# An adaLN transformer block on eight cores: the shift moves into the biases, and the work is dealt out anew

### What does this kernel compute?

```python
mod = (_silu(c) @ wmod).reshape(2, 6, 1, -1)
sa, ca, ga, sb, cb, gb = (mod[:, i] for i in range(6))
ga = (2 * (ga >= 0) - 1) * jnp.maximum(jnp.abs(ga), 0.25)      # gb likewise
h = _layernorm(x) * (1 + ca) + sa                              # x: (2, 2048, 256)
x = x + ga * attention(h)
h = _layernorm(x) * (1 + cb) + sb
x = x + gb * ffn(h)

def attention(x):
    q, k, v = split_heads(x @ W_qkv + b_qkv)                   # 16 heads of 16
    attn = where(mask, q @ k.T * scale, -inf)                  # keys 0, 1, 2, 4, ... 1024 tokens back
    return merge_heads(softmax(attn) @ v) @ W_proj + b_proj

def ffn(x):
    # base and shared low-rank branch, and the 2 best of 6 routed low-rank branches
    return x @ base_W.T + base_b + shared(x) + routed(x)
```

### Which lines change?

- The shift of the first norm leaves the transposed tokens: hT_hi and hT_lo hold only the scaled values. TensorE multiplies the shift with the weights (bias_columns), and the result is added to the projection's biases (biases). ScalarE's second pass over the transposed tokens (hT_whole) is gone; VectorE multiplies and subtracts in one instruction (hT_rest).
- Of the high parts, ScalarE makes four blocks and VectorE two; normalisation of slots 1 and 3 changes engines between ScalarE and VectorE, and VectorE makes the high part of the query weights.
- The scores of both halves come in one stretch on TensorE, with less value projection between them. GpSimd makes 12 of 24 score products (before 10) and 5 of 12 probability products of each half (before 4 and a presum of two, which is dropped).
- The gates are computed earlier; GpSimd's scaling of wproj stands between the score and the probability products, that of wbase and wup ahead of the second norm.
- The identity (circ) is loaded on ScalarE's queue, the query weights on SyncE's.

```diff
-QK_P = [(0, 3), (0, 7), (1, 8), (0, 8), (0, 9), (0, 10), (0, 11), (1, 9), (1, 10), (1, 11)]
+QK_P = [(0, 3), (0, 7), (1, 3), (1, 7), (0, 8), (0, 9), (0, 10), (1, 8), (0, 11), (1, 9), (1, 10), (1, 11)]
 QK_V = [(h, k) for h in range(PARTS) for ks in V_ROUNDS for k in ks if (h, k) not in QK_P]
 
-PV_ORDER = [[0, 8, 1, 2, 3, 9, 4, 5, 6, 11, 7], [0, 8, 1, 2, 9, 3, 4, 5, 6, 11, 7]]
-PRESUMMED = [9, 10]
-PV_V = list(range(NV))
-PV_P = list(range(NV, ND))
+PV_ORDER = [[0, 8, 9, 1, 10, 2, 3, 11, 4, 5, 6, 7], [0, 8, 1, 2, 9, 3, 4, 10, 5, 6, 11, 7]]
+PV_V = list(range(1, NV))
+PV_P = [0] + list(range(NV, ND))
...
+BY_ACT = [0, 3]
+BY_DVE = [1, 2]
+HI_V = [(2, 1), (1, 1)]
+HI_A = [(2, 0), (1, 0), (0, 0), (0, 1)]
+WARM = 20
...
                 first, n = LN_SLOTS[i]
                 sp.dma_start(xs[:, first:first + n, :], x_v[:, first:first + n, :]).then_inc(ld_x[i], 16)
 
+            def load_weights(n):
+                sp.dma_start(wqkv_sb[:, :, n * D:(n + 1) * D], wqkv_v[:, :, n * D:(n + 1) * D]).then_inc(ld_w[n], 16)
+
             load_x(0)
             load_x(1)
-            sp.dma_start(circ_sb[:, 0:P], circ[:, 0:P]).then_inc(ld_ident, 16)
             sp.dma_start(bqkv_sb[:, :], bqkv).then_inc(ld_bias, 16)
             load_x(2)
-            sp.dma_start(wqkv_sb[:, :, 2 * D:3 * D], wqkv_v[:, :, 2 * D:3 * D]).then_inc(ld_w[2], 16)
+            load_weights(0)
             load_x(3)
+            load_weights(2)
             sp.dma_start(wmodT_sb[:, :, :], wmodT.rearrange("(c p) n -> p c n", p=P)).then_inc(ld_modT, 16)
             for dst, src in ((circ_sb[:, P:2 * P], circ[:, P:2 * P]), (sel_sb[:, :, :], sel), (mask_sb[:, :], mask),
                              (maskrow_sb[:, :, :], maskrow)):
...
             own_norm(0)
-            own_norm(1)
+            other_norm(1)
             weights_rest(SPLIT[0])
+            weights_rest(SPLIT[1])
             other_norm(2)
-            weights_rest(SPLIT[1])
             weights_rest(SPLIT[2])
-            other_norm(3)
+            own_norm(3)
             for h, k in QK_P:
                 qk_product(h, k)
-            pv_products(0, PV_P[:3])
-            presum(0)
-            pv_products(0, PV_P[3:])
-            pv_products(1, PV_P[:3])
             pool.wait_ge(gates_done, 1)
             pool.wait_ge(ld_scaled, 64)
             scale(wproj_sb[:, :, :], HALVES, 0)
-            presum(1)
             gated_bias()
             residual_bias(0)
-            pv_products(1, PV_P[3:])
+            pv_products(0, PV_P)
+            pv_products(1, PV_P)
             residual_bias(1)
-            second_norm(0)
             scale(wbase_sb[:, :, :], HALVES, 1)
             g_.tensor_tensor(wup_sb[:, :], wup_sb[:, :], gates[0:NG + 1, 1, :], ALU.mult).then_inc(scaled_done, 1)
+            second_norm(0)
             second_norm(1)
             second_norm(2)
...
-                for k in range(HALVES):
+                for k in [k for i, k in HI_A if i == g]:
                     act.wait_ge(hT_full, HALVES * GROUPS.index(g) + k + 1)
-                    s.activation(hT_hi[:, k, g * CW:(g + 1) * CW], pT[k][:, :], ACT.Identity,
-                                 bias=modT[:, 0, 0, k:k + 1], scale=modT[:, 0, 1, k:k + 1]).then_inc(hi_done, 1)
-
-            def hT_whole(g):
-
-                for k in range(HALVES):
-                    s.activation(pT[k][:, :], pT[k][:, :], ACT.Identity,
-                                 bias=modT[:, 0, 0, k:k + 1], scale=modT[:, 0, 1, k:k + 1]).then_inc(whole_done, 1)
+                    s.activation(hT_hi[:, k, g * CW:(g + 1) * CW], pT[k][:, :], ACT.Copy,
+                                 scale=modT[:, 0, 1, k:k + 1]).then_inc(hi_a, 1)
 
             def weights_hi(n):
 
                 act.wait_ge(ld_w[n], 16)
                 at = slice(n * D, (n + 1) * D)
-                s.activation(wqkv_hi[:, :, at], wqkv_sb[:, :, at], ACT.Copy).then_inc(whi_done, 1)
+                s.activation(wqkv_hi[:, :, at], wqkv_sb[:, :, at], ACT.Copy).then_inc(whi_a, 1)
...
                     .then_inc(loraT_done, 1)
 
             act.dma_start(cT_sb[:, :], cT).then_inc(ld_c, 16)
+            act.dma_start(circ_sb[:, 0:P], circ[:, 0:P]).then_inc(ld_ident, 16)
             act.dma_start(wmod_sb[:, :, :], wmod.rearrange("(k p) n -> p k n", p=P)).then_inc(ld_mod, 16)
-            load_weights(1)
-            load_weights(0)
+            act.dma_start(wqkv_sb[:, :, D:2 * D], wqkv_v[:, :, D:2 * D]).then_inc(ld_w[1], 16)
             act.wait_ge(ld_c, 16)
             s.activation(silu[:, 0, :], cT_sb[:, :], ACT.Exp, scale=-1.0).then_inc(expc_done, 1)
             normalise_own(0)
-            normalise_own(1)
             weights_hi(1)
             hT_part(2)
-            weights_hi(0)
-            hT_whole(2)
             weights_hi(2)
             keys_out(2)
             queries_copy()
             hT_part(1)
-            hT_whole(1)
             queries_biased()
             values_out(2, 0)
+            normalise_own(3)
             keys_out(1)
             hT_part(0)
-            hT_whole(0)
             values_out(2, 1)
             keys_out(0)
+            scores_out(0)
             values_out(1, 1)
-            scores_out(0)
+            gates_out()
+            exponentials(0)
+            scores_out(1)
             values_out(1, 0)
-            exponentials(0)
             values_out(0, 0)
-            scores_out(1)
             values_out(0, 1)
             exponentials(1)
-            gates_out()
             attention_out(0)
             attention_out(1)
             attention_out(2)
...
+                dve.wait_ge(rstd_done, BY_DVE.index(i) + 1)
+                normalise(i, xhat[:, first:first + n, :], xs[:, first:first + n, :], n).then_inc(xhat_v, 1)
 
             def negated_means(i):
                 n = LN_SLOTS[i][1]
                 dve.wait_ge(stats_done, i + 1)
                 v.tensor_scalar(nmean[:, i, 0:n], mv[:, i, 0:n, 0], -1.0, None, ALU.mult).then_inc(nmean_done, 1)
 
+            def hT_part(g):
+
+                dve.wait_ge(modT_done, 1)
+                for k in [k for i, k in HI_V if i == g]:
+                    dve.wait_ge(hT_full, HALVES * GROUPS.index(g) + k + 1)
+                    v.tensor_scalar(hT_hi[:, k, g * CW:(g + 1) * CW], pT[k][:, :], modT[:, 0, 1, k:k + 1], None,
+                                    ALU.mult).then_inc(hi_v, 1)
+
             def hT_rest(g):
 
                 for k in range(HALVES):
-                    dve.wait_ge(whole_done, HALVES * GROUPS.index(g) + k + 1)
+                    dve.wait_ge(*hi_ready(g, k))
                     at = slice(g * CW, (g + 1) * CW)
-                    v.tensor_tensor(hT_lo[:, k, at], pT[k][:, :], hT_hi[:, k, at], ALU.subtract).then_inc(lo_done, 1)
+                    v.scalar_tensor_tensor(hT_lo[:, k, at], pT[k][:, :], modT[:, 0, 1, k:k + 1],
+                                           hT_hi[:, k, at].bitcast(F32), ALU.mult, ALU.subtract).then_inc(lo_done, 1)
+
+            def weights_hi(n):
+
+                dve.wait_ge(ld_w[n], 16)
+                at = slice(n * D, (n + 1) * D)
+                v.tensor_copy(wqkv_hi[:, :, at], wqkv_sb[:, :, at]).then_inc(whi_v, 1)
+
+            def biases(i, first, last, src):
+                dve.wait_ge(bias_full, i)
+                dve.wait_ge(ld_bias, 16)
+                v.tensor_tensor(bias_sb[:, first:last], src[:, first:last], bqkv_sb[:, first:last], ALU.add)\
+                    .then_inc(bias_done, 1)
 
             def silu_column():
 
                     .then_inc(probs_done, 1)
 
             def pv_products(h, ks):
+                dve.wait_ge(val_read, value_fills(h, 0))
+                dve.wait_ge(shifted, h + 1)
...
                     v.tensor_tensor(prod[h][k][:, :].rearrange("p (a d) -> p a d", d=DH),
-                                    pr.unsqueeze(2).broadcast_to([P, PH, DH]), values_at(h, k), ALU.mult)\
-                        .then_inc(pvv_done, 1)
+                                    pK[h][:, k * PH:(k + 1) * PH].unsqueeze(2).broadcast_to([P, PH, DH]),
...
             def residual(i):
                 h, t, n = PIECES[i]
             negated_means(0)
             silu_column()
             stats_slots(1)
-            negated_means(1)
             silu_wide()
+            normalise_slots(1)
             shift_scale()
+            hT_part(2)
+            weights_hi(0)
             stats_slots(2)
             hT_rest(2)
+            biases(1, 0, 2 * HALVES, pB["QK"])
+            stats_slots(3)
+            negated_means(3)
             normalise_slots(2)
-            stats_slots(3)
             modulation_sums(0, 3)
-            normalise_slots(3)
+            hT_part(1)
             hT_rest(1)
             modulation_sums(3, MC)
-            qk_products(0, 0, 2)
+            qk_products(0, 0, 4)
+            gate_columns()
             hT_rest(0)
-            qk_products(0, 2, NV)
+            qk_products(0, 4, NV)
             qk_products(1, 0, NV)
-            gate_columns()
```

(133 more changed lines are left out.)

28 lines of the change are left out of this document (11 added, 17 removed).

### What does the profiler show before the change?

One profiled execution on the slowest core, in us unless ns is written; L12 is line 12 of the kernel. 1 busy time (PEld: TensorE's weight loads), 2 busy tenths in 40 slices (PEclk: granted clock), 3 DMA queues, 4 the chain that ended last, 5 costly groups with the idle time before them and its releaser, 6 DMA issues.

```text
span 82.2 us, 1362 instructions; the slowest of 8 cores (77.5 to 82.2 us)
## 1 busy us (share of the span) xinstructions
PE 72.5 (88%) x481; PEld 56.8 (69%) x482; DVE 60.1 (73%) x161; ACT 31.9 (39%) x59; POOL 41.8 (51%) x55
## 2 busy tenths in 40 slices
PE   4996797999992499999999999999999996989960
PEld 1331794788980389965877769978988994769830
DVE  1058015899989992899999673999997849689940
ACT  0603637916898059705052252400040041464110
POOL 2006460592499008904990059937999994430000
PEclk9999955589999655799999999999999999999999
DMA  1699999993141000000000000000000000000033
GB/s 15 167 200 258 293 299 284 345 300 117 54 109 28 0 8 0 0 0 4 0 8 0 0 0 0 0 0 8 0 0 4 0 0 0 0 0 8 4 128 128
DMA packets 5274, 5.69 MB, mean 69 GB/s; under 512 B 1161, under 2 KB 4370, under 8 KB 5266
## 3 DMA queue, kind: packets, MB, share of 16 engines
q1 hardware_dynamic: 4306, 4.54, 18.6%
q10 hardware_dynamic: 960, 1.05, 5.1%
HBM read 5.06 MB, written 0.52 MB: 68 GB/s over the span
## 4 chain that ended last, share of the span: by engine, by line
DVE 33%; POOL 19%; DMA 15%; PE 11%; issue 10%; ACT 6%; ACTq 2%; POOLq 1%; DVEq 0%
DMA wqkv_sb<-in_wqkv 15%; POOL prod L365 11%; DVE xhat L575 9%; DVE prod L655 9%; DVE hT_lo L599 3%; POOL xs L343 3%; DVE bn L567 2%; PE pQ L1049 2%; POOL rstd L314 2%; PE pA L906 2%; ACT hT_hi L435 2%; PE pQ L1062 2%; POOL prod L373 2%; ACT pA L441 2%; ACT keys_back L415 2%
## 5 line engine op out<-in xcount | busy, mean ns | idle before, releaser
L365 POOL TENSOR_TENSOR prod<-probs,vals 128x512 f32<-128x512 f32 x8 | 8.8, 1120 | 6.8 <-DVE probs L683 6.8
L358 POOL TENSOR_TENSOR prod<-queriesT,keys_back 128x512 f32<-128x512 f32 (+1 forms) x6 | 7.1, 1193 | 7.5 <-ACT keys_back L415 7.5
L697 DVE TENSOR_TENSOR prod<-pS,vals 128x512 f32<-128x512 f32 x15 | 9.1, 683 | 0.0
L655 DVE TENSOR_TENSOR prod<-pQ,keys_own 128x512 f32<-128x512 f32 x14 | 8.5, 680 | 0.0
L313 POOL TENSOR_TENSOR vareps<-mv,lnc 128x2 f32<-128x2 f32 (+2 forms) x7 | 1.4, 206 | 13.4 <-DVE mv L570 13.4
L567 DVE BATCH_NORM_STATS2 bn<-xs 128x6 f32<-128x256 f32 x12 | 4.3, 412 | 5.2 <-DMA xs<-in_x 5.2
L1006 PE MATMUL pQ<-circ_sb,prod 128*128 128x128 f32 x66 | 8.1, 274 | 0.0
L575 DVE TENSOR_SCALAR xhat<-xs,mv,rstd 128x256 f32<-128x256 f32 x8 | 7.3, 976 | 0.4 <-POOL rstd L314 0.4
L1006 PEld LDWEIGHTS pQ<-circ_sb,prod 128*128 128x128 f32 x66 | 7.4, 142 | 0.3 <-DVE prod L697 0.2
L840 PE MATMUL pS<-warm_sb 128*128 128x512 bf16 x16 | 6.3, 582 | 1.2 <-DVE warm_sb L785 1.2
L906 PE MATMUL pA<-hT_lo,wqkv_hi 128*128 128x512 f32 x12 | 4.2, 482 | 2.7 <-DVE hT_lo L599 2.7
(11 more groups left out here) (145 smaller groups left out, 179.7 us busy)
## 6 DMA issues: line engine op xcount, KB each, us to landing
xs<-in_x SPq DMA_DIRECT2D x2, 512.0 KB, 11.3
wmodT_sb<-in_wmodT SPq DMA_DIRECT2D x1, 1024.0 KB, 14.0
xs<-in_x SPq DMA_DIRECT2D x2, 256.0 KB, 5.0
wmod_sb<-in_wmod ACTq DMA_DIRECT2D x1, 512.0 KB, 7.3
wqkv_sb<-in_wqkv ACTq DMA_DIRECT2D x2, 256.0 KB, 10.3
wqkv_sb<-in_wqkv SPq DMA_DIRECT2D x1, 256.0 KB, 11.5
wproj_sb<-in_wproj SPq DMA_DIRECT2D x1, 256.0 KB
wbase_sb<-in_wbase SPq DMA_DIRECT2D x1, 256.0 KB
```

Of the source, the lines that this page charges most:

```text
L358: ins = g_.tensor_tensor(dst[:, :, a:b], queriesT[:, :, h * PW + a:h * PW + b], keys, ALU.mult)
L365: g_.tensor_tensor(prod[h][k][:, :].rearrange("p (a d) -> p a d", d=DH), probs[h][:, k, :].unsqueeze(2).broadcast_to([P, PH, DH]), values_ ...
L655: v.tensor_tensor(prod[h][k][:, :].rearrange("p (a t) -> p a t", a=HALVES), pQ[:, :, h * PW:(h + 1) * PW], keys, ALU.mult).then_inc(qkv_do ...
L697: v.tensor_tensor(prod[h][k][:, :].rearrange("p (a d) -> p a d", d=DH), pr.unsqueeze(2).broadcast_to([P, PH, DH]), values_at(h, k), ALU.mult)\
```

### What were the times without the change?

| | |
|---|---|
| time of the kernel | 84.26 us, median of 3 (83.92 to 84.29) |
| the profiled execution's own time | 83.95 us |
| its span on the slowest core | 82.2 us (cores: 77.5 to 82.2) |
| busy, share of the span | PE 72.5 us (88%), DVE 60.1 (73%), POOL 41.8 (51%), ACT 31.9 (39%) |
| chain that ended last, by engine | DVE 33%, POOL 19%, DMA 15%, PE 11%, issue 10%, ACT 6% |
| idle ahead of POOL's probability products | 6.8 us in 2 waits, for DVE's probs |
| idle ahead of POOL's products with keys_back | 7.5 us in 2 waits, for ACT's keys_back |

### What was predicted before the run?

The prediction took VectorE to bound the middle of the kernel. From 84.26 us it took 1.1 us for the earlier residual sum and 1.2 us at the end, giving 82.0 us, rounded, with a range from 80.3 to 84.0.

### Faster or slower?

The kernel now needs 11.3% more time.

| | before | changed |
|---|---|---|
| time, median of 4 | 84.09 us (82.76 to 84.29) | 93.13 us (92.36 to 95.65) |
| ratio, 95% interval | | 1.113 (1.074 to 1.153) |
| profiled execution, its span | 83.95 us, 82.2 us | 93.19 us, 91.0 us |
| busy: PE, DVE, ACT, POOL | 72.5, 60.1, 31.9, 41.8 us | 79.5, 56.3, 26.1, 43.6 us |
| chain that ended last | DVE 33%, POOL 19%, DMA 15%, PE 11% | PE 66%, DVE 14%, DMA 10%, POOL 0% |

The kernel became 9 us slower, about 11%, where 82.0 us had been predicted. The ratio and its interval come from the executions whose two dies ran alike, of which the changed kernel has two; that makes the interval wide. VectorE and ScalarE have less to do than before (56.3 for 60.1 us, 26.1 for 31.9), as intended, and TensorE is the engine that the chain now names for two thirds of the span.

A forecast was written before the change was run, and what follows sets the result against it.

The forecast's parts named there:

- score products to end near 39 us: VectorE, middle of the kernel: score products end 2.7 us earlier, with 12 instead of 14 and the gates ahead of them.
- that normalisation: VectorE ahead of its score products: the second and fourth normalisation, the last taking 4.26 us, was to leave VectorE.
- ScalarE's second pass (1.44 us a group): Ahead of the low parts: this ScalarE pass, 1.44 us a group, was to leave the way to them.
- The second exponential: ScalarE's exponential of the second half: begins at about 52.1 us behind all value evictions, before at 52.45 us.
- The interval from the end of the second half's probabilities to the first residual sum: VectorE's late stage: probabilities near 54 us, then 14 products in 8.5 us; residual sum about 1.1 us earlier than 63.71.
- At the end 1.2 us fall away with GpSimd's scalings: Second norm: GpSimd's residual bias no longer delays it and 1.25 us beside wbase's scaling goes; 1.2 of 1.6 us counted.
- The way to the other side: VectorE waits for query weights, TensorE's clock falls: 2 us lost, 1 us at second exponential, 85.0 us; chance of slower 0.12.
- a fall of the clock in the group-1 stage: TensorE idles in the group-1 stage and its clock falls; with the query-weights wait, a loss of 2 us.

### Why was the prediction wrong?

The prediction was 82.0 us (80.3 to 84.0) for a kernel that measured 93.1, with 84.1 before. The main cause of the outcome is one call: VectorE makes the gates' columns ahead of the last low parts of the transposed tokens. With that call alone put back behind the score products, the kernel took 87.5 us; that is 5.6 of the 9.0 us. In the traces of the two kernels, 2.9 us of the difference come from TensorE's wait of 2.44 us for the low parts, and 3.1 us from the clock granted after this wait, which was half (0.50) while TensorE summed the first half's scores: 48 matmuls took 5.35 us, and 2.80 in the kernel with the call moved back.

Point by point:

- "Gates move ahead of them; I expect its score products to end near 39 us, 2.7 us earlier." This is the step that failed. They ended at 46.1 us, 4.4 us later than before. The prediction counted what VectorE is rid of before the products and took the gates' move as free. The gates took 4.6 us where they had taken 2.4, at a place where TensorE soon had nothing else to do. VectorE's idle time at this place, 1.8 us in the kernel before and 0.6 us in the changed one with the call moved back, was never set against that cost. With the call moved back the products ended at 41.5 us, so 4.6 of the 7.1 us by which they missed "near 39" are the gates. The other 2.5 fit the late start of the whole stage (the first products at 32.2 us for 30.1), which is the next point.
- The work that TensorE gets was not in the sum at all. The shift times the weights is 24 one-column matmuls, two rounds of which (8 matmuls and 1.50 us each, at a granted clock of 0.50) stand ahead of the end of the own keys. In a kernel whose late stage (everything from the score products on) was put back as before, leaving them out took the time from 86.33 to 83.62 us: 2.7 us. With them left out and all else as changed it was 90.9 for 93.1, against 83.27 and 84.09 of the kernel before beside them. The own keys themselves came 6.7 us late (25.8 for 19.1 us). Besides the two rounds that is modT (shift and scale), which came 1.5 us later, the low clock until 25 us, and TensorE's new order, in which a round for the queries (1.82 us) goes ahead of the keys' last one; these were not tried one by one.
- "The change takes that normalisation off VectorE and ScalarE's second pass (1.44 us a group) off the way to the low parts": both happened, each in a group of its own. In group 1, from the high parts to the eviction of the keys, the changed kernel needs 4.2 us for 7.7 before. ScalarE's second pass was not what held this group up: it had ended at 24.8 us, and the low parts began at 27.20, right behind VectorE's normalisation of 4.26 us. TensorE waited 2.72 us for them, its clock was 0.50 from 28 to 34 us behind that wait, and it stays at 1.00 in the changed kernel. (VectorE normalised the third and fourth slot, not the second and fourth, as the prediction says; the change gives it the second, which took 0.73 us ahead of modT.) In group 0 it is the second pass: the low parts began 2.25 us after the high ones before, and 0.7 us after them in the kernel with the gates put back. But the own keys came 6.7 us late, so none of this became a lead. With the columns left out and the late stage as before, the kernel took as long as before (83.62 and 83.27 us, ratio 0.999 to 1.015): the gains of the first stages were no larger than their costs.

```profile
27.20 1.28 DVE L599 TENSOR_TENSOR hT_lo<-pA,hT_hi 128x512 fp32r<-128x512 f32 x2
```

```profile
27.93 2.07 PE L906 MATMUL pA<-hT_lo,wqkv_hi 128*128 128x512 f32 x4 [2.72 <-DVE hT_lo L599]
```

- "The second exponential begins at about 52.1 us, behind all evictions, and bounds what follows": it began at 62.0, and it did stand behind them for 4 us. Yet with this exponential moved ahead of the evictions the kernel took 93.0 us; TensorE's list bounded the stretch, and the first residual sum waited 2.30 us for it. The interval from the end of the second half's probabilities to the first residual sum was sized about right (8.5 us measured, 8.6 counted).
- "At the end 1.2 us fall away with GpSimd's scalings": for the first piece 1.6 us did (from residual sum to normalised tokens 5.2 us before, 3.6 after). From the first residual sum to that of the third piece it is 6.8 us before and 6.5 after, because the second and third wait for TensorE (1.64 us for the second). So 0.3 us reached the end, and the term of 1.2 us was too large.
- The way to the other side that the prediction named, VectorE waiting for the query weights, did not happen: it began their high part the moment it was free, at 15.2 us. It feared a fall of the clock in the group-1 stage; low clock came in the own group's stage and in the scores. The 85.0 us that it gave for this way are far from 93.1.

The rest of the 9.0 us is 3.4 with the gates put back. The columns' 2.7 us would be most of it; that is argued from the kernels with the late stage as before, and no kernel had the gates put back and the columns left out. What the new order of the late stage costs by itself is not resolved: the kernel with only the gates put back has a ratio of 1.030 (1.026 to 1.035), the one with the whole late stage put back 1.037 (1.025 to 1.048). Also open is the price of wmod's later landing (modT at 12.8 to 15.9 us on the slowest cores of the changed kernel and the six made from it, 12.0 before; over all eight cores 11.5 to 14.6 us in the changed kernel and 10.4 to 13.6 before); it was not tried alone.

### What carries over to other kernels?

Before moving a step earlier on an in-order engine, look for the next step behind it that another engine waits for, for the idle time ahead of that step, and for the work that the waiting engine still has. What is covered by neither becomes a wait, and when TensorE runs dry there, the half clock after the wait can cost as much again (2.9 and 3.1 us here). Work that goes to "the engine with room" is to be put in the sum with its place in that engine's list: 24 one-column matmuls, 16 of them ahead of the first keys, cost 2.7 us of the kernel's time, and the gains of the first stages were no larger than their costs. The step that ended last is to be named group by group, as it was VectorE's normalisation in one group and ScalarE's pass in the next. And where the chain moves to another engine (TensorE from 11% to 66%), test a new order against that engine's list first.

### What was not expected of the hardware?

**Tiny instructions of VectorE beside GpSimd.** A VectorE instruction on 128x4 elements took 1.20 us and one on 128x2 elements 1.27 us (gabs from 35.79 and modT from 36.98 us in the changed kernel), where the like took 0.16 us at other places. GpSimd's timeline of the same stretch:

```profile
35.69 2.53 POOL L370 TENSOR_TENSOR prod<-queriesT,keys_back 128x512 f32<-128x512 f32 x2
38.18 1.26 POOL L370 TENSOR_TENSOR prod<-queriesT,keys_own 128x512 f32<-128x512 f32 x1
```

GpSimd's three products change over near 36.95, 38.18 and 39.4 us; the two small instructions end at 36.99 and 38.25, and the 128x512 one (0.69 us in the kernel with the gates put back) at 39.99, 0.6 us after the third. Each seems to have waited for the GpSimd instruction that was running. The Trainium skill says so ("SBUF — State Buffer", section "SBUF: two separate sides"): a VectorE instruction with two inputs in SBUF, or in a mode that uses two ports, shares a pair of SBUF ports with GpSimd, one instruction holds the pair as a whole, and "the other fully blocks". This trace agrees, with those ends. The same happens in the kernel before, where gabs took 1.21 us at 42.02. It makes a chain of tiny steps dear wherever GpSimd streams.

**The clock after one wait.** One wait of 2.44 us, ahead of which TensorE had been busy for 2.15 of 2.30 us, was followed by 0.50 of the clock until 48.4 us, 7.7 us after the wait had ended and although TensorE was busy again the whole time. In the kernel before, a wait of 2.72 us, until 27.93, was followed by 0.50 from 28 to 34 us in the same way, and with the gates put back, where no wait of this length stands, the clock stayed at 1.00. The Trainium skill ("TensorE: Matmul & The Clock Gate", section "HAM oscillation — how this bites in real kernels") describes waits between bursts that throw the clock back; the trace agrees in kind, with 0.50 granted from 43.1 to 48.4 us.
